# A graph and mixture-of-experts layer: six tiles of edge rows move from GpSimd's gathers to SyncE's row transfers

### Which function is being tuned?

```python
N_NODES, D = 3125, 256                      # x: 3125 x 256; src, dst: 50000 edges
def gnn(x, src, dst, w, W1, W2, W3):
    agg = segment_sum(x[dst], src, N_NODES)
    h = relu((agg + w * x) @ W1.T)          # W1: 64 x 256
    h = relu(h @ W2.T)                      # W2: 32 x 64
    h = relu(h @ W3.T)                      # W3: 256 x 32
    return h + x
def ffn(x, Wg, bg, W1, b1, W2, b2):
    top_w, top_i = top_k(x @ Wg + bg, 2)    # 8 experts
    gate = sum(one_hot(top_i) * softmax(top_w)[..., None], axis=1)
    return sum(gate[:, e:e+1] * (gelu(x @ W1[e] + b1[e]) @ W2[e] + b2[e]) for e in range(8))
x = x + gnn(layernorm(x), ...)
x = x + ffn(layernorm(x), ...)              # hidden width 1024
```

### Which lines change?

SyncE fetches the rows of the last six of the 32 dense tiles (26 to 31), row by row: for each partition it loads three node numbers into registers and issues three transfers of 256 bytes; this is done for two groups of three tiles. GpSimd gathers the other 386 tiles, with 8 semaphores instead of 16. ScalarE issues the loads of the weight halves behind its own conversions. VectorE adds h3 to x for all seven groups, and GpSimd for none. The experts are chosen for all 25 tiles at once. The loads of b1 are cut into two and of b2 moved, and TensorE's idle matmuls before the first token tiles are placed differently.

```diff
 DENSE = 32
 DENSE_COLS = 1600
 DENSE_HOTS = 3
+SP_TILES = 6
+SP_GROUP = 3
+SP_ROWS = 128
 COLS = (48, 64, 80, 84, 84)
 FIRST_TILE = (32, 80, 144, 224, 308)
 FIRST_SORTED = tuple(n - DENSE for n in FIRST_TILE)
...
 LATE_HALVES = 11
 SORTS = len(COLS)
 Z_SLOTS = 84
-Z_SEMS = 16
+Z_SEMS = 8
 HOT_RING = 8
 PERM_RING = 8
 GAP_RING = 4
...
 SLOT_COLS = 10
 SLOT_CHUNKS = TOPK * TILES // SLOT_COLS
 ACT_CHUNKS = (2, 4)
-POOL_QUADS = 5
 ROW = D + EXPERTS
 MIDDLE_ROW = NODES // 2
 QUAD = 4
...
 
             if not (isinstance(n, int) and n <= 0):
                 eng.wait_ge(S[name], n)
+
+        def wait_tile(eng, t):
+
+            by_row = t - (DENSE - SP_TILES)
+            if 0 <= by_row < SP_TILES:
+                for landed in rows_in[by_row]:
+                    eng.wait_ge(landed, 16 * SP_ROWS)
+            else:
+                n = t if t < DENSE else t - SP_TILES
+                eng.wait_ge(z_in[n % Z_SEMS], 16 * (n // Z_SEMS) + 16)
 
         def hold(eng):
 
...
                              z_tab[:, bass.ds(g * GROUP, GROUP), :]).then_inc(S["z_stored"], 16)
             for s in range(2):
                 sp.dma_start(stage[:, s, :], wflat[0, :, s * HALF:(s + 1) * HALF]).then_inc(w_in[s], 16)
-            with sp.Fori(1, CHUNKS) as i:
-                for s in range(2):
-                    sp.wait_ge(S["w_lo_ok"], 2 * i + (s - 1))
-                    sp.dma_start(stage[:, s, :], wflat[bass.ds(i, 1), :, s * HALF:(s + 1) * HALF].rearrange(
-                        "q p n -> p (q n)")).then_inc(w_in[s], 16)
+            sp.wait_ge(S["edges_in"], 32)
+            sp.wait_ge(S["z_stored"], 16 * GROUPS)
+            for first in range(0, SP_TILES, SP_GROUP):
+                at = DENSE - SP_TILES + first
+                for p in range(P):
+                    nodes = nc.values_load_multi_w_load_instructions(
+                        dst_i[p:p + 1, at:at + SP_GROUP], engines=(mybir.EngineType.SP,), min_val=0, max_val=ROWS - 1,
+                        skip_runtime_bounds_check_because="a node of the graph")[1]
+                    for k, node in enumerate(nodes):
+                        sp.dma_start(dense_rows[at + k][p:p + 1, :], z_table[bass.ds(node, 1), :]).then_inc(
+                            rows_in[first + k][p // SP_ROWS], 16)
             sp.wait_ge(S["zeros"], 4)
             zeros32 = zero16[:, :].bitcast(fp32)
             for table, n, run in ((x_table.bitcast(fp32), ROW, ROW // 11), (out, D, P // 2)):
...
 
             def store_x1(g):
                 quad = slice(QUADS[g].start, QUADS[g].stop)
-                if g < POOL_QUADS:
-                    sp.wait_ge(S["x1_ok"], g + 1)
-                else:
-                    sp.wait_ge(S["x1_last"], g + 1 - POOL_QUADS)
+                sp.wait_ge(S["x1_ok"], g + 1)
                 sp.dma_start(table_x1[:, quad, :], xs[:, quad, :]).then_inc(x1_stored[g], 16)
 
             def store_normed(g):
...
             store_normed(2)
             store_x1(5)
             store_x1(6)
-            for g in range(3, len(QUADS)):
+            store_normed(3)
+            late = EXPERTS * HID // 2
+            b1_row = b1.rearrange("(o n) -> o n", o=1)
+            sp.wait_ge(S["logits_ok"], len(BATCHES))
+            sp.wait_ge(S["x1_ok"], len(QUADS))
+            sp.wait_ge(S["gates_ps"], len(QUADS))
+            sp.dma_start(b1_rep[:, late:], b1_row[:, late:].broadcast_to([P, late])).then_inc(S["biases_in"], 16)
+            for g in range(4, len(QUADS)):
                 store_normed(g)
             for g in range(len(QUADS)):
                 sp.wait_ge(x_stored[g], 32)
-            sp.dma_start(b2_rep, b2.rearrange("(o n) -> o n", o=1).broadcast_to([P, EXPERTS * D])).then_inc(S["biases2_in"], 16)
             sp.wait_ge(S["gate_sum"], 1)
             sp.dma_start(table_x32[:, 0:TILES, D:], te(gates_e)).then_inc(S["gates_stored"], 16)
-            sp.wait_ge(S["logits_ok"], len(BATCHES))
-            sp.dma_start(b1_rep, b1.rearrange("(o n) -> o n", o=1).broadcast_to([P, EXPERTS * HID])).then_inc(S["biases_in"], 16)
+            sp.dma_start(b1_rep[:, 0:late], b1_row[:, 0:late].broadcast_to([P, late])).then_inc(S["biases_in"], 16)
+            sp.dma_start(b2_rep, b2.rearrange("(o n) -> o n", o=1).broadcast_to([P, EXPERTS * D])).then_inc(S["biases2_in"], 16)
 
             def turn(t, s):
 
...
             pool.sem_inc(S["consts"], 1)
 
 
-            def gather_z(n, rows):
+            def gather_z(t, rows):
+                n = t if t < DENSE else t - SP_TILES
                 if n >= Z_SEMS:
                     pool.wait_ge(z_in[n % Z_SEMS], 16 * (n // Z_SEMS))
                 pool.indirect_dma_start(
                     out=rows, out_offset=None, in_=z_table,
-                    in_offset=bass.IndirectOffsetOnAxis(ap=dst_i[:, n:n + 1], axis=0)).then_inc(z_in[n % Z_SEMS], 16)
+                    in_offset=bass.IndirectOffsetOnAxis(ap=dst_i[:, t:t + 1], axis=0)).then_inc(z_in[n % Z_SEMS], 16)
 
             pool.wait_ge(S["edges_in"], 32)
             pool.wait_ge(S["z_stored"], 16 * GROUPS)
-            for n in range(DENSE):
-                gather_z(n, dense_rows[n])
+            for t in range(DENSE - SP_TILES):
+                gather_z(t, dense_rows[t])
             for c in range(SORTS):
 
                 pool.wait_ge(S["sorted_ok"], c + 1)
...
 
             pool.wait_ge(S["pair_done"], FIRST_PAIR[SORTS])
             pool.memset(ones128, 1.0).then_inc(S["const2"], 1)
-            pool.wait_ge(S["xs_ok"], TILES)
-
-            def x1_rows(g):
-                rows = xs_flat[:, QUADS[g].start * D:QUADS[g].stop * D]
-                pool.wait_ge(S["h3_sb_ok"], g + 1)
-                pool.tensor_tensor(rows, h3_sb[g % 2][:, 0:len(QUADS[g]) * D], rows, ALU.add).then_inc(S["x1_ok"], 1)
-
-            for g in range(POOL_QUADS):
-                x1_rows(g)
 
             def gates_by_expert():
 
...
                 rows = xs_flat[:, QUADS[g].start * D:QUADS[g].stop * D]
                 dve.wait_ge(S["xs_ok"], TILES)
                 dve.wait_ge(S["h3_sb_ok"], g + 1)
-                dve.tensor_tensor(rows, h3_sb[g % 2][:, 0:len(QUADS[g]) * D], rows, ALU.add).then_inc(S["x1_last"], 1)
+                dve.tensor_tensor(rows, h3_sb[g % 2][:, 0:len(QUADS[g]) * D], rows, ALU.add).then_inc(S["x1_ok"], 1)
 
             def x1_stats(g):
-                if g < POOL_QUADS:
-                    dve.wait_ge(S["x1_ok"], g + 1)
-                else:
-                    x1_rows(g)
-                    dve.wait_ge(S["x1_last"], g + 1 - POOL_QUADS)
+                dve.wait_ge(S["x1_ok"], g + 1)
                 for i in QUADS[g]:
                     dve.bn_stats(bn[:, i, :], xs[:, i, :]).then_inc(S["stats2"], 1)
                 dve.wait_ge(S["stats2"], QUADS[g].stop)
...
                                   ALU.add).then_inc(S["logits_ok"], 1)
                 dve.wait_ge(S["logits_ok"], b + 1)
 
-            def route(a, b, signal=None):
-
-                at, e_b = slice(a * EXPERTS, b * EXPERTS), bcast(e_iota[:, :], b - a)
+            def route():
+
+                experts = bcast(e_iota[:, :], TILES)
 
                 def first_of(values, v, idx, mask):
-                    step(dve.tensor_reduce(v[:, a:b], te(values[:, at]), AX.X, ALU.max))
-                    step(dve.tensor_tensor(te(eq[:, at]), te(values[:, at]), bcast_in(v[:, a:b], EXPERTS), ALU.is_equal))
-                    step(dve.scalar_tensor_tensor(te(cand[:, at]), te(eq[:, at]), -float(EXPERTS), e_b, ALU.mult, ALU.add))
-                    step(dve.tensor_reduce(idx[:, a:b], te(cand[:, at]), AX.X, ALU.min))
-                    step(dve.tensor_tensor(te(mask[:, at]), te(cand[:, at]), bcast_in(idx[:, a:b], EXPERTS), ALU.is_equal))
+                    step(dve.tensor_reduce(v, te(values), AX.X, ALU.max))
+                    step(dve.tensor_tensor(te(eq), te(values), bcast_in(v, EXPERTS), ALU.is_equal))
+                    step(dve.scalar_tensor_tensor(te(cand), te(eq), -float(EXPERTS), experts, ALU.mult, ALU.add))
+                    step(dve.tensor_reduce(idx, te(cand), AX.X, ALU.min))
+                    step(dve.tensor_tensor(te(mask), te(cand), bcast_in(idx, EXPERTS), ALU.is_equal))
 
                 first_of(logits, v1, i1, first1)
-                step(dve.scalar_tensor_tensor(logits2[:, at], first1[:, at], -3.0e38, logits[:, at], ALU.mult, ALU.add))
+                step(dve.scalar_tensor_tensor(logits2, first1, -3.0e38, logits, ALU.mult, ALU.add))
                 first_of(logits2, v2, i2, first2)
-                step(dve.tensor_tensor(both[:, at], first1[:, at], first2[:, at], ALU.add))
-                last = dve.tensor_tensor(te(tmp[:, at]), te(both[:, at]), bcast_in(valid[:, a:b], EXPERTS), ALU.mult)
-                if signal:
-                    last.then_inc(S[signal], 1)
-                else:
-                    step(last)
+                step(dve.tensor_tensor(both, first1, first2, ALU.add))
```

(50 more changed lines are left out.)

### What did one profiled run look like?

The page is one execution under the profiler, slowest core; times in us unless marked ns, Lnnn a source line. Parts: engine busy times, 40 slices in busy tenths (PEclk is TensorE's granted clock), DMA queues, the critical chain, the costliest instruction groups (busy, mean ns, idle before and its releaser), DMA issues. The chain is left out here.

```text
span 943.4 us, 16561 instructions
## 1 busy us (share of the span) xinstructions
PE 662.9 (70%) x3552; PEld 364.0 (39%) x3552; DVE 623.5 (66%) x1856; ACT 453.5 (48%) x1164; POOL 551.3 (58%) x541
## 2 busy tenths in 40 slices
PE   8664635644663366438774389388999999999993
PEld 7332212211220122104331147135666666666662
DVE  6879859958993699738774378945545555555551
ACT  4467608913970099312103268534454545554541
POOL 2577777777777777777777522023454445454542
PEclk9655555555555555558997555599999999999998
DMA  6211111121222123412113224639999999999994
GB/s 177 61 27 39 37 27 49 50 71 36 72 82 70 27 83 93 131 44 58 47 48 91 65 68 142 206 131 171 177 168 180 171 180 181 177 177 179 155 171 67
DMA packets 203854, 98.75 MB, mean 105 GB/s; under 512 B 167025, under 2 KB 187270, under 8 KB 203526
## 3 DMA queue, kind: packets, MB, share of 16 engines
q1 hardware_dynamic: 179654, 69.58, 34.6%
q0 software_dynamic: 23296, 27.79, 16.8%
q10 hardware_dynamic: 832, 0.48, 0.2%
HBM read 46.26 MB, written 15.08 MB: 65 GB/s over the span
## 5 line engine op out<-in xcount | busy, mean ns | idle before, releaser
L469 POOL DMA_INDIRECT shared<-z_table,dst_i x374 | 367.4, 982 | 138.7 <-issue 111.6
L1315 PE MATMUL ps<-shared 128*128 128x256 f16 x420 | 145.1, 380 | 156.0 <-DMA shared<-z_table,dst_i 98.3
L1065 ACT ACTIVATE w_lo<-iota,w_lo 128x96 f16<-128x96 f16 (+3 forms) x360 | 126.6, 353 | 133.3 <-DVE w_lo L650 133.3
L686 DVE TENSOR_SCALAR shared<-shared,lanes 128x256 f16<-128x256 f16 x420 | 123.7, 315 | 84.3 <-PE ps L1315 83.8
L1315 PEld LDWEIGHTS ps<-shared 128*128 x420 | 43.8, 104 | 247.4 <-issue 238.2
L1300 PE MATMUL ps<-w_lo 128*128 128x180 f16 (+3 forms) x360 | 103.6, 320 | 42.6 <-DVE w_lo L670 31.5
L1077 ACT ACTIVATE w_lo<-w_lo 128x96 f16<-128x96 f16 (+3 forms) x360 | 126.7, 353 | 4.1 <-PE ps L1300 4.1
L670 DVE TENSOR_SCALAR w_lo<-iota,w_lo 128x84 f16<-128x84 f16 (+3 forms) x360 | 113.7, 321 | 0.0
L1481 PE MATMUL ps<-w_hi,xs 128*128 x448 | 101.8, 273 | 5.0 <-DMA xs<-xs 2.2
L1084 ACT ACTIVATE w_hi<-stage 128x512 f16<-128x512 f32 x64 | 39.7, 622 | 136.2 <-DMA stage<-in_weights 105.6
L1482 PE MATMUL ps<-w_lo,xs 128*128 x448 | 101.8, 273 | 0.0
(11 more groups left out here) (239 smaller groups left out, 1242.4 us busy)
## 6 DMA issues: line engine op xcount, KB each, us to landing
stage<-in_weights SPq DMA_DIRECT2D x64, 256.0 KB
shared<-z_table,dst_i POOLq DMA_INDIRECT x374, 2.4
shared<-in_b SPq DMA_DIRECT2D x1, 4096.0 KB, 17.6
out<-xs SPq DMA_DIRECT2D x6, 512.0 KB, 3.0
xs<-in_x SPq DMA_DIRECT2D x4, 640.0 KB, 7.7
xs<-xs SPq DMA_TRANSPOSE x112
x_table<-shared SPq DMA_DIRECT2D x6, 256.0 KB, 2.7
x_table<-xs SPq DMA_DIRECT2D x6, 256.0 KB, 2.4
```

The costliest lines, as they stand in the source:

```text
L469: pool.indirect_dma_start(out=rows, out_offset=None, in_=z_table, in_offset=bass.IndirectOffsetOnAxis(ap=dst_i[:, n:n + 1], axis=0)).then_ ...
L686: dve.tensor_scalar(hot[:, n % HOT_RING, :], iota_wide, lanes[:, n:n + 1], None, ALU.is_equal).then_inc(S["hot_ok"], 1)
L1065: act.activation(at["gap"][:, j % GAP_RING], iota1[:, 0:PAIRS[c]], ACT.Abs, bias=at["less_pair"][:, j:j + 1]).then_inc(S["gap_ok"], 1)
L1315: pe.matmul(ps_wide[:, bass.ds(block, WIDE)], z_ring[:, bass.ds(tile, P)], hot[:, n % HOT_RING, :], start=False, stop=False, skip_group_ch ...
```

### How fast was the old version?

| what | value |
|---|---|
| time before, median of 3 (lowest, highest) | 953.58 us (951.79, 956.67) |
| the profiled execution's own time, its span | 945.11 us, 943.4 us |
| TensorE, VectorE, ScalarE, GpSimd busy | 70%, 66%, 48%, 58% |
| GpSimd busy in 120 to 190 us, 190 to 290 us, 290 to 400 us | 52.99, 76.46, 83.56 us |
| chain of waits, shares of the span | DMA of the scatters 25%, issue 6% |
| first scatter in the chain | 649.74 us |
| first choice of experts (eight tiles) in the chain | 567.11 to 572.5 us |
| one of VectorE's additions of h3 for four tiles (L804) | 1.22 us |
| first gather of tokens issued; its data used by ScalarE | 619.04; 621.90 us |
| wait of GpSimd for other engines in the gathers | 25.0 us for the table, 2.1 us for TensorE |

### What was predicted before the run?

The prediction took GpSimd's gathers to bound the edge stage; gains of 5.6 (gathers) + 2 (routing) + 4 (first tokens) = 11.6 us turn 953.6 into 942 us, 8 times in 10 between 932 and 958.

### What happened to the run time?

The kernel now needs 9.8% more time.

The kernel became slower: 1044.11 us, median of 4 runs (1041.73 to 1046.48), against 952.68 us; ratio 1.098, 95% interval 1.093 to 1.103. The forecast was 942 us.

A forecast was written before the change was run, and what follows sets the result against it.

The forecast's parts named there:

- The step that failed: SyncE's row transfers: 768 at 0.33 us issue plus 0.07 us register work, 307 us; 256 register loads under 0.5 us each.
- The strongest way to the other side: SyncE's pace: at 1.2 us a register load SyncE ends at 645 us, kernel about 1100 us; chance of slower 0.15.
- The gathers: Edge stage on GpSimd: six gathers fewer take away 7.5 us, about 5.6 us left after waiting for the first tile's indices.
- The routing and the first tokens: After the edges: choice of experts and additions, net gain 2 us; idle matmuls off the first tokens' path, about 4 us.
- The scatters: Behind the first tokens, setting the kernel's end: they only move forward; no gain of their own in the sum.
- The weights' loads: Weights from ScalarE's queue: one load in flight fewer, but paced by the gathers, so counted as nothing.

The follow-up runs named there:

- the first experiment: The changed kernel with one register load of six node numbers for each partition instead of two of three: 991.89 us, ratio 1.045.

### Why was the prediction wrong?

**The main cause.** The kernel is 91 us slower because SyncE's instruction stream for the row transfers ends at 609 us, while TensorE wants the first tile of SyncE's second group at 490 us; TensorE stands for 119.4 us in one wait, VectorE and ScalarE stand behind it, and GpSimd too once its gathers end at 528 us. In the two profiled executions the dense products end 114.7 us later than before, and the stages behind them give 13.4 us of it back. With all 768 transfers but only two register loads (the same numbers for all partitions, which leaves out these tiles' sums), SyncE ended at 283 us, nothing waited, and the kernel took 934.4 us, 0.988 of the kernel before (0.982 to 0.994); with no row transfers and the rest of the change, 938.2 us, also 0.988. With one load of six numbers for each partition instead of two of three, SyncE ended at 558 us, the wait was 74.1 us, and the kernel took 991.9 us: end, wait and time move together.

**The step that failed: SyncE was reckoned to be in time, with a register load of three node numbers under 0.5 us.** The prediction gave 0.33 us of issue and 0.07 us of register work for each transfer, 307 us in all; with 256 loads of at most 0.5 us, SyncE would have ended by 30.9 + 307 + 128 = 466 us, before the rows are wanted. The load was mis-sized by a factor of about two: 0.944 us, 256 times, 242 us instead of 128 us at most. The transfers were nearer: 0.44 us each, 338 us, which is 31 us more than reckoned, at a shorter issue (0.225 us) but with gaps between the instructions. Start at 28.8 us, 338 us and 242 us make 609 us. With the transfers as measured, a load had room for (490 - 28.8 - 338) / 256 = 0.48 us; at 0.5 us SyncE would have ended at 495 us, about 5 us late instead of 119. No row of the profile before had a register load by SyncE, so nothing there showed "under 0.5 us" for it; the nearest were loads by other engines, with medians of 0.28 to 0.58 us for one number, and TensorE's loads of four numbers, in the instruction list of the kernel before:

```profile
L1305 PEldq TENSOR_LOAD <-shared x210: 325/329/529, 79.0 to 539.7; - x105
```

At 0.329 us a load SyncE would have ended at 28.8 + 338 + 84 = 451 us, in time. Why SyncE's load takes longer than TensorE's stays open.

**What a load costs.** On SyncE three numbers took 0.944 us, five 1.358 us, six 1.567 us: 0.32 us and 0.208 us a number; the price for five was forecast from the other two (1.36 us). The expectation set before the first experiment, a price of 0.95 us whatever the number, fell with that. The Trainium skill, page "DMA: Bandwidth & Descriptors", section "Latency and other measured facts", gives a floor of about 600 ns for a `tensor_load`; this trace goes below it on TensorE (0.33 us for four numbers) and lies above it on SyncE. With that 0.6 us SyncE would have ended at an estimated 28.8 + 256 x (0.6 + 1.32) = 520 us, late as well. The Trainium skill, page "Runtime: NRT & Kernel Launch", section "Instruction fetch mechanics", puts the runtime's own register loads at about 200 ns a register. SyncE's 0.208 us for each further number is of that size, though SyncE's loads read SBUF and those of the Trainium skill's sentence read HBM; TensorE's 0.33 us for four numbers is below it.

**The strongest way to the other side was named rightly and given too little chance.** It said that at 1.2 us a load, instead of under 0.5 us, SyncE would end at 645 us and the kernel take about 1100 us; at the 0.944 us measured it was 609 us and 1044 us. A chance of 0.15 for slower was too small: the forecast rested on an instruction without a measured duration on that engine, repeated 256 times, and by the prediction's own figures SyncE was late from (490 - 30.9 - 307) / 256 = 0.59 us a load on.

**The gathers: near.** Six fewer were to bring 7.5 us less about 1.9 us of waiting for the first sort's indices, 5.6 us. From the first gather to the last the changed kernel took 497.9 us instead of 502.7 us, 4.8 us less, and GpSimd waited 2.5 us for those indices. (The last gather started 6.1 us earlier, but 1.3 us of that is an earlier first gather in this execution.) In the run with two register loads, also with six gathers fewer, it was 501.0 us, 1.7 us less, so the size is not settled to better than 3 us. In the changed kernel it is worth nothing, since the dense products end 114.7 us later.

**The routing and the first tokens: the sum right, the parts not.** The forecast was 2 us and 4 us; the trace shows 4.5 us up to the counting of the experts' tokens and 3.1 us from there to the first scatter. The first is firm: that stage took 50.6 to 50.7 us in all seven traces with the change, 55.2 us before; the second took 43.5 to 45.1 us, 47.7 us before. Which part of the change brought how much, no run separates. With GpSimd gathering all tiles the kernel measured 0.988 of the time before.

**The scatters: not shown to move the outcome.** They were to move forward only; from the first scatter to the end it was 302.7 us in the changed kernel and 299.2 us before. The other six runs lie between 295.4 and 297.8 us, so a difference of a few us between two executions can't be put down to the change.

**The weights' loads: right that they do not count in time, for a kernel that the gathers pace.** Issued by ScalarE or by SyncE, without row transfers, the kernel took 938.2 and 936.6 us. The Trainium skill, page "DMA: Bandwidth & Descriptors", section "Issuing engines are not separate DMA queues", says that transfers issued by different engines run on the same 16 DMA engines; these two times agree with that. In the changed kernel itself, with the gathers already done, the last 11 halves came 2.7 us apart, each waiting for its own load; whether two loads in flight would shorten that 30.7 us was not tried.

**How near it was.** With five tiles fetched by SyncE, five numbers in one load, it ended at 478 us, nothing waited, and the kernel took 931.5 us, 0.986 of the time before (0.980 to 0.991). With three tiles it ended at 320 us and the kernel took 935.8 us, 0.985. Whether either is better than none (0.988) is not settled by these intervals: most of the gain is there without any row transfer. The forecast, 942 of 953.6 us, is 0.988 too; that the runs in which SyncE was in time came out there is partly luck, as the gathers brought less than reckoned and the routing more.

### What carries over to other kernels?

An engine that looks idle is not a free worker: multiply each instruction of its new loop, register loads and the gaps between instructions too, by the count, and set the end of that stream against the time at which its first reader wants the data. Before or after that time was what mattered here: an end at 478 us cost no wait, 558 us cost 74 us of waiting, 609 us 119 us. If one instruction in the loop has no measured duration, work out the price at which the loop is just in time (here 0.48 us a load); if no row shows that instruction on that engine below it, the forecast is open, and the chances should say so.

### What did the runs show of the hardware?

- A register load by SyncE from SBUF took 0.944, 1.358 and 1.567 us for three, five and six numbers, which is 0.32 us and 0.208 us for each number (fewer than three were not measured), while TensorE's sequencer loads four numbers in 0.33 us in the same kernel. The first load, with no row transfer before it, took 0.87, 1.28 and 1.47 us.
- A transfer of one 256-byte row at an address from a register held SyncE 0.43 to 0.44 us, of which 0.225 us is the issue, 0.066 us two register instructions and the rest gaps; with the address computed once and used again, 0.33 us.
- 768 such transfers beside GpSimd's gathers left a gather's median at 0.944 us and the gathers' spacing at 1.29 us, both as in the kernel before.
